# Two transformer layers on one core: ScalarE's norms and casts in another slot of the turn, first stack loads of layer 2 in other slots, the last batch's end in halves

**Profiler page.** How to read it: one execution, slowest core, us unless ns; L and a number is a source line. 1 busy time by engine, 2 the same in 40 slices (tenths; PEclk the granted TensorE clock), 3 DMA queues, 4 the chain that set the end, 5 groups by cost and what they waited for, 6 DMA issues and landing times.

```text
span 606.8 us, 9505 instructions
## 1 busy us (share of the span) xinstructions
PE 521.1 (86%) x3190; PEld 283.7 (47%) x3190; DVE 408.4 (67%) x1200; ACT 315.7 (52%) x590; POOL 202.8 (33%) x269
## 2 busy tenths in 40 slices
PE   7888889977899688989979898998898998998872
PEld 3432334433443244555545555454575546643641
DVE  6699787776689766875765667477566863554463
ACT  2466675776666575566655455434426442654321
POOL 5423552364246332553363414313014000410101
PEclk8999999998999899999998899789998998999988
DMA  5454542131224731137425533342023200000000
GB/s 132 148 151 125 143 134 73 41 112 57 90 95 150 174 71 71 71 88 135 107 65 123 121 89 92 67 89 53 10 45 71 47 8 1 19 2 0 2 18 17
DMA packets 29656, 47.17 MB, mean 78 GB/s; under 512 B 4632, under 2 KB 15128, under 8 KB 29096
## 3 DMA queue, kind: packets, MB, share of 16 engines
q1 hardware_dynamic: 28480, 45.72, 28.9%
q10 hardware_dynamic: 1128, 0.85, 0.7%
HBM read 27.22 MB, written 18.87 MB: 76 GB/s over the span
## 4 chain that ended last, share of the span: by engine, by line
PE 53%; DVE 24%; ACT 11%; issue 6%; POOL 4%; DMA 1%; POOLq 0%; DVEq 0%; ACTq 0%
PE ps L604 11%; PE ps L557 10%; PE ps L676 7%; DVE ps L1212 6%; PE ps L524 6%; PE ps L807 3%; PE ps L522 3%; PE ps L551 2%; DVE NM L1202 2%; DVE terms L1318 2%; PE ps L542 2%; ACT xn L975 2%; DVE KS L1476 2%; DVE stats L1186 2%; PE ps L727 2%
## 5 line engine op out<-in xcount | busy, mean ns | idle before, releaser
L836 ACT ACTIVATE PG<-ps 128x512 f32<-128x512 f32 x320 | 179.3, 597 | 150.4 <-PE ps L557 97.2
L1212 DVE CUSTOM_DVE_ANT_0 ps<-ps,below 128x512 f32<-128x512 f32 (+1 forms) x256 | 158.1, 636 | 73.5 <-PE ps L524 37.9
L557 PE MATMUL ps<-QS,K 128*128 128x512 f32 x320 | 120.5, 462 | 6.1 <-ACT PG L836 6.1
L604 PE MATMUL ps<-PG,V 128*32 128x512 f32 (+3 forms) x1024 | 97.9, 456 | 2.1 <-DVE ON L1259 1.1
L524 PE MATMUL ps<-K,QS 96*128 96x256 f32 (+3 forms) x256 | 76.8, 352 | 8.4 <-DVE NM L1212 8.4
L1202 DVE TENSOR_REDUCE NM<-ps 128x2 f32<-128x512 f32 (+1 forms) x96 | 65.8, 692 | 26.0 <-PE ps L542 22.7
L557 PEld LDWEIGHTS ps<-QS,K 128*128 128x128 f32 x320 | 57.0, 200 | 48.6 <-issue 22.8
L522 PE MATMUL ps<-KS,QS 96*128 96x256 bf16 (+3 forms) x256 | 65.5, 307 | 12.8 <-DVE NM L1212 11.4
L551 PE MATMUL ps<-QS,KS 128*128 128x128 bf16 (+3 forms) x256 | 62.9, 307 | 9.2 <-ACT PG L836 6.5
L1049 POOL TENSOR_TENSOR rstd<-ve,half 128x4 f32<-128x4 f32 x20 | 20.4, 1019 | 130.8 <-DVE ve L1194 102.9
L1155 POOL TENSOR_SCALAR_AFFINE_SELECT PG<-PG 128x512 f32<-128x512 f32 x64 | 40.4, 653 | 57.8 <-ACT PG L836 57.2
(11 more groups left out here) (162 smaller groups left out, 678.6 us busy)
## 6 DMA issues: line engine op xcount, KB each, us to landing
scr<-QC SPq DMA_DIRECT2D x24, 512.0 KB, 2.8
QS<-scr SPq DMA_DIRECT2D x64, 128.0 KB
scr<-room SPq DMA_DIRECT2D x20, 256.0 KB, 2.6
QS<-scr SPq DMA_DIRECT2D x15, 288.0 KB
KS<-scr SPq DMA_DIRECT2D x15, 288.0 KB
QS<-scr SPq DMA_DIRECT2D x64, 64.0 KB
x<-in_x SPq DMA_DIRECT2D x4, 256.0 KB, 3.1
out_x<-x SPq DMA_DIRECT2D x4, 256.0 KB, 2.3
```

The lines of the kernel that those rows point to most:

```text
L557: mm = pe.matmul(bank.rearrange("p (h q) -> p h q", h=HG), keys[:, SEQ[n] % 2, P * j:P * j + P], QS2[:, heads, P * i:P * i + P], start=(ke ...
L604: mm = pe.matmul(out, v, p, start=(j == 0), stop=(j == NT - 1), skip_group_check=True)
L836: act.activation(PG[:, n % 2, unit_place(LAYER[n], (u + k) % UNITS), :], ps[:, ST0 + (u + k) % 3, :], ACT.Exp, scale=scale).then_inc(exp_d ...
L1212: dve.tensor_tensor_reduce(out=bank[:, 0:w], in0=bank[:, 0:w], in1=below[:, T - w:T], scale=-1.0, scalar=-NEG, op0=ALU.add, op1=ALU.min, a ...
```

**Timings so far.**

| what | us |
|---|---|
| time, median of 3 executions (lowest, highest) | 604.26 (600.18, 611.01) |
| profiled execution: its time, its span | 608.54, 606.8 |
| TensorE busy (matmuls), VectorE, ScalarE, GpSimd | 521.1, 408.4, 315.7, 202.8 |
| exponential of a 128x512 tile on ScalarE, mean | 0.597 |
| one 128x128 affine of a norm on ScalarE, median | 0.48 |
| one VectorE product of a 128x512 tile in the experts (lines 1476, 1483, 1494) | 0.69 to 0.70 |
| chain of waits, from the first gate product of batch 3 to the end of the last expert's down projection | 577.09 to 597.31 |
| chain of waits, from there to the end of the span | 597.31 to 606.8 |

**Reference program.**

```python
x = x + layernorm(attn(layernorm(x)))                 # layer 1: 16 heads of 8, causal, rotary embedding
x = x + layernorm(ffn(layernorm(x)))                  # layer 2, as below

def ffn(x):                                           # 16 heads of 64 = 32 plain + 32 rotary channels
    x = x + attention_latent(rmsnorm(x, w_ln1))       # keys and values from a latent of 16 channels
    xn = rmsnorm(x, w_ln2)
    comb = top2_of_8(softmax(xn @ Wgate + expert_bias))   # renormalised weights of the two best experts
    routed = sum_e comb[:, e] * (silu(xn @ Wg[e]) * (xn @ Wu[e])) @ Wd[e]
    shared = (silu(xn @ sWg) * (xn @ sWu)) @ sWd
    return x + shared + routed
```

**Change tried.** Four things change. In the plan, `ln1n`, `lna` and `lnb` (affines on ScalarE) go from the second slot to the third, and `x2T`, `parts1`, `parts1b`, `latv` and a few others move by a slot. Layer 2's four stack loads of batch 0 go from every second slot of turns 12 and 13 to the third slot of turns 12, 13, 14 and 15. Batch 1's expert stages move by a slot or a part of one. In the end after the last turn, the down projection of batch 2 is issued in five parts around batch 3's output projection, `fin` of batch 2 comes later, the router's two steps follow each other, and batch 3's residual sum, its second norm, its last sum and its final norm are done in halves: two of four row tiles as soon as TensorE has them (the others go into a second PSUM bank), and half of the affines on VectorE. The output of batch 3 is stored in two DMAs, and GpSimd no longer adds it.

```diff
 # the plan, in part: (turn, slot)
-    plan += prep1(2, ((1, 0), (1, 1), (1, 2), (2, 0), (2, 0), (2, 1), (3, 1), (3, 2)))
+    plan += prep1(2, ((1, 0), (1, 2), (1, 3), (2, 0), (2, 0), (2, 2), (3, 0), (3, 1)))
...
-    plan += row(0, ((5, 1), "o1T", 0), ((5, 3), "o1y", 0), ((7, 0), "o1y2", 0), ((7, 1), "lna", 0), ((8, 0), "lna2", 0),
-                ((8, 1), "lnb", 0), ((8, 2), "x2T", 0), ((9, 0), "qabs", 0), ((9, 0), "kst", 0), ((9, 0), "latv", 0),
-                ((9, 1), "kst2", 0), ((9, 1), "qabs", 1))
+    plan += row(0, ((5, 1), "o1T", 0), ((5, 3), "o1y", 0), ((7, 0), "o1y2", 0), ((7, 2), "lna", 0), ((8, 0), "lna2", 0),
+                ((8, 2), "lnb", 0), ((8, 3), "x2T", 0), ((9, 0), "qabs", 0), ((9, 0), "kst", 0),
+                ((9, 1), "kst2", 0), ((9, 1), "qabs", 1), ((9, 2), "latv", 0))
...
-    plan += row(0, ((12, 0), "load2", 0), ((12, 2), "load2", 1), ((13, 0), "load2", 2), ((13, 2), "load2", 3))
+    plan += row(0, ((12, 2), "load2", 0), ((13, 2), "load2", 1), ((14, 2), "load2", 2), ((15, 2), "load2", 3))
...
-    plan += row(3, ((33, 1), "o2T", 0), ((33, 1), "o2y", 0)) + row(2, ((33, 1), "y3", 0))
-    plan += row(3, ((33, 1), "rms2", 0), ((33, 1), "x3T", 0), ((33, 1), "logit", 0)) + row(2, ((33, 1), "fin", 0))
-    plan += [(33, 2, name, 3, part) for name, part in (
-        ("route", 0), ("shared", 0), ("route2", 0), ("pairA", 0), ("pairA", 1), ("combT", 0), ("pairA", 2), ("y3part", 0),
-        ("pairB", 0), ("y3part", 1), ("pairB", 1), ("pairA", 3), ("y3part", 2), ("pairB", 2), ("y3part", 3), ("pairB", 3),
-        ("y3part", 4), ("y3", 0), ("fin", 0))]
+    plan += [(33, 1, name, b, part) for name, b, part in (
+        ("y3part", 2, 0), ("o2T", 3, 0), ("y3part", 2, 1), ("o2y", 3, 0), ("y3part", 2, 2), ("y3part", 2, 3), ("y3part", 2, 4),
+        ("y3", 2, 0), ("rms2", 3, 0), ("x3T", 3, 0), ("logit", 3, 0))]
+    plan += [(33, 2, name, b, part) for name, b, part in (
+        ("route", 3, 0), ("route2", 3, 0), ("shared", 3, 0), ("pairA", 3, 0), ("pairA", 3, 1), ("combT", 3, 0), ("fin", 2, 0),
+        ("pairA", 3, 2), ("pairB", 3, 0), ("pairA", 3, 3), ("pairB", 3, 1), ("y3part", 3, 0), ("pairB", 3, 2), ("y3part", 3, 1),
+        ("pairB", 3, 3), ("y3part", 3, 2), ("y3part", 3, 3), ("y3part", 3, 4), ("y3", 3, 0), ("fin", 3, 0))]
 # SyncE, fin of batch 3
+                    for lo in (2, 0):
+                        sp.wait_ge(last_out[lo // 2], 1)
+                        sp.dma_start(out_seq[b][:, lo:lo + 2], xs[b][:, lo:lo + 2, :]).then_inc(out_sent, 16)
 # ScalarE, batch 3: the affines of rms2 and fin on two row tiles of four
-                affine(xn, hres[b], rstd[2], None).then_inc(xn_ready, 1)
+                affine(xn, hres[b], rstd[2], None, range(2) if b == B - 1 else range(NT)).then_inc(xn_ready, 1)
...
 # VectorE, batch 3
+            def last_sum(dst, first, u, ready, k):
+                for t in (0, 2):
+                    if t == 0:
+                        dve.wait_ge(ready, 1)
+                    else:
+                        full(u)
+                    y = ps[:, BK_O if t else bank_of(u), :].rearrange("p (t c) -> p t c", t=NT)
+                    dve.tensor_tensor(dst[:, t:t + 2, :], first[:, t:t + 2, :], y[:, t:t + 2, :], ALU.add).then_inc(last_added, 1)
+                    dve.wait_ge(last_added, 2 * k + t // 2 + 1)
+                    for s in (t, t + 1):
+                        last = dve.bn_stats(stats[:, s, :], dst[:, s, :])
+                step(last)
+            def rms2(b, _):
+                if b == B - 1:
+                    dve.wait_ge(scale_ready, SCALE_OF["rms2", b])
+                    dve.wait_ge(bank_full, TURN_OF[TILE0["rms2", b] - 1] + 1)
+                    for t in range(2, NT):
+                        last = dve.tensor_scalar(xn[:, t, :], hres[b][:, t, :], rstd[2][:, t:t + 1], None, ALU.mult)
+                    last.then_inc(last_xn, 1)
+            def fin(b, _):
+                if b == B - 1:
+                    dve.wait_ge(scale_ready, SCALE_OF["fin", b])
+                    for t in range(2, NT):
+                        last = dve.scalar_tensor_tensor(out=y_c[:, t, :], in0=y_c[:, t, :], scalar=rstd[3][:, t:t + 1],
+                                                        in1=xs[b][:, t, :], op0=ALU.mult, op1=ALU.add)
+                    last.then_inc(last_half, 1)
+                    dve.wait_ge(last_half, 1)
+                    for t in range(2, NT):
+                        last = dve.tensor_scalar(xs[b][:, t, :], y_c[:, t, :], nmean[3][:, t:t + 1], None, ALU.add)
+                    last.then_inc(last_out[1], 1)
+                    dve.wait_ge(yc_normed, b + 1)
+                    dve.tensor_tensor(xs[b][:, 0:2, :], xs[b][:, 0:2, :], y_c[:, 0:2, :], ALU.add).then_inc(last_out[0], 1)
```

More of the change, by code:

```diff
@@ L105, in beside @@
     plan += [(1, 1, "clear2", 0, 0), (-1, 3, "erow", 0, 0)]
-    plan += prep1(2, ((1, 0), (1, 1), (1, 2), (2, 0), (2, 0), (2, 1), (3, 1), (3, 2)))
+    plan += prep1(2, ((1, 0), (1, 2), (1, 3), (2, 0), (2, 0), (2, 2), (3, 0), (3, 1)))
     plan += row(2, ((4, 3), "v1", 0), ((8, 2), "v1c", 0))
     plan += [(5 + g, 0, "load1", 2, g) for g in range(G)]
-    plan += prep1(3, ((5, 0), (5, 1), (5, 2), (6, 0), (6, 0), (6, 1), (7, 1), (7, 2)))
+    plan += prep1(3, ((5, 0), (5, 2), (5, 3), (6, 0), (6, 0), (6, 2), (7, 0), (7, 1)))
     plan += row(3, ((8, 3), "v1", 0), ((12, 2), "v1c", 0))
     plan += [(9 + g, 0, "load1", 3, g) for g in range(G)]
-    plan += row(0, ((5, 1), "o1T", 0), ((5, 3), "o1y", 0), ((7, 0), "o1y2", 0), ((7, 1), "lna", 0), ((8, 0), "lna2", 0),
-                ((8, 1), "lnb", 0), ((8, 2), "x2T", 0), ((9, 0), "qabs", 0), ((9, 0), "kst", 0), ((9, 0), "latv", 0),
-                ((9, 1), "kst2", 0), ((9, 1), "qabs", 1))
+    plan += row(0, ((5, 1), "o1T", 0), ((5, 3), "o1y", 0), ((7, 0), "o1y2", 0), ((7, 2), "lna", 0), ((8, 0), "lna2", 0),
+                ((8, 2), "lnb", 0), ((8, 3), "x2T", 0), ((9, 0), "qabs", 0), ((9, 0), "kst", 0),
+                ((9, 1), "kst2", 0), ((9, 1), "qabs", 1), ((9, 2), "latv", 0))
     plan += rope(0, 0, ((10, 0), (10, 1), (10, 2))) + rope(0, 2, ((11, 0), (11, 1), (11, 2)))
-    plan += row(0, ((12, 0), "load2", 0), ((12, 2), "load2", 1), ((13, 0), "load2", 2), ((13, 2), "load2", 3))
-    plan += row(1, ((9, 1), "o1T", 0), ((10, 1), "o1y", 0), ((12, 0), "o1y2", 0), ((12, 1), "lna", 0), ((13, 0), "lna2", 0),
-                ((13, 1), "lnb", 0), ((13, 2), "x2T", 0), ((14, 0), "qabs", 0), ((14, 0), "kst", 0), ((14, 0), "latv", 0),
-                ((14, 1), "kst2", 0), ((14, 1), "qabs", 1))
+    plan += row(0, ((12, 2), "load2", 0), ((13, 2), "load2", 1), ((14, 2), "load2", 2), ((15, 2), "load2", 3))
+    plan += row(1, ((9, 1), "o1T", 0), ((10, 1), "o1y", 0), ((12, 0), "o1y2", 0), ((12, 2), "lna", 0), ((13, 0), "lna2", 0),
+                ((13, 2), "lnb", 0), ((13, 3), "x2T", 0), ((14, 0), "qabs", 0), ((14, 0), "kst", 0),
+                ((14, 1), "kst2", 0), ((14, 1), "qabs", 1), ((14, 2), "latv", 0))
     plan += rope(1, 0, ((15, 0), (15, 1), (15, 2))) + rope(1, 2, ((16, 0), (16, 1), (16, 2)))
@@ L124, in beside @@
     plan += row(2, ((13, 1), "o1T", 0), ((13, 3), "o1y", 0), ((16, 1), "o1y2", 0), ((16, 2), "lna", 0), ((17, 0), "lna2", 0),
-                ((17, 1), "lnb", 0), ((17, 2), "x2T", 0), ((18, 0), "qabs", 0), ((18, 2), "qabs", 1))
+                ((17, 2), "lnb", 0), ((17, 3), "x2T", 0), ((18, 0), "qabs", 0), ((18, 2), "qabs", 1))
     plan += rope(2, 0, ((19, 0), (19, 1), (19, 2))) + rope(2, 2, ((20, 0), (20, 1), (20, 2)))
-    plan += row(2, ((20, 1), "kst", 0), ((20, 2), "kst2", 0), ((20, 2), "latv", 0))
+    plan += row(2, ((20, 1), "kst", 0), ((21, 0), "kst2", 0), ((20, 2), "latv", 0))
     plan += [(21 + g, 0, "load2", 2, g) for g in range(G)]
-    plan += row(3, ((17, 0), "o1T", 0), ((17, 1), "o1y", 0), ((18, 1), "o1y2", 0), ((18, 2), "lna", 0), ((19, 1), "lna2", 0),
-                ((19, 2), "lnb", 0), ((20, 3), "x2T", 0), ((21, 0), "qabs", 0), ((21, 1), "qabs", 1))
+    plan += experts(0, 21, (1, 5, 6, 7, 8, 9, 10, 12, 14, 16, 15, 15, 17, 17, 18, 18, 19, 19, 21))
+    plan += row(3, ((17, 1), "o1T", 0), ((17, 2), "o1y", 0), ((18, 1), "o1y2", 0), ((18, 2), "lna", 0), ((19, 1), "lna2", 0),
+                ((20, 0), "lnb", 0), ((20, 3), "x2T", 0), ((21, 1), "qabs", 0), ((21, 1), "qabs", 1))
     plan += rope(3, 0, ((22, 0), (22, 1), (22, 2))) + rope(3, 2, ((23, 0), (23, 1), (23, 2)))
@@ L134, in beside @@
     plan += [(17, 0, "experts_in", 0, 0)]
-    plan += experts(0, 21, (1, 5, 6, 7, 8, 9, 10, 12, 14, 16, 15, 15, 17, 17, 18, 18, 19, 19, 21))
-    plan += experts(1, 25, (1, 4, 5, 6, 7, 8, 8, 9, 9, 10, 10, 11, 12, 12, 13, 13, 14, 15, 17))
-    two = experts(2, 29, (0, 1, 3, 4, 5, 6, 6, 7, 7, 8, 9, 10, 10, 11, 11, 12, 13, 14, 14))
+    plan += experts(1, 25, (1, 4, 5, 7, 8, 9, 9, 10, 10, 11, 11, 12, 12, 13, 13, 14, 14, 15, 17))
+    two = experts(2, 29, (1, 2, 3, 4, 5, 6, 6, 7, 7, 8, 9, 10, 10, 11, 11, 12, 13, 14, 14))
```

(59 more changed lines are left out.)

**Effect.** Faster: a run takes 4.1% less time than it did.

The changed kernel takes 578.22 us (median of 4, 575.97 to 579.1) and the kernel before 602.94 us (median of 4). The ratio is 0.9585, with a 95% interval from 0.9534 to 0.9635: 4.2% faster, about 25 us.

A forecast was written before the change was run, and what follows sets the result against it. TensorE was taken to set the pace in the turns, a serial chain in the end. From 604.3 us, 5 us net for the turns and 7.5 us for the end leave 591.8; 593 us was forecast, range 584 to 602.

The forecast's parts named there:

- the change can give back, in the turns, only the time in which TensorE stands still: In the turns: TensorE is busy most of each turn, so only its standstills can be recovered; 5 us net.
- a third of 13.3 us of TensorE's waits for ScalarE: In the turns: of 6.8 us waiting for normed tiles and 6.5 us for exponentials queued behind norms, a third returns.
- 2 us for new stalls: In the turns: 2 us taken off because the fourth slot now has three exponentials, the second affines and the cast.
- statistics that have one slot more to arrive: In the turns: ScalarE's norms come one slot later, so their statistics have more time; no size of its own.
- The 2.5 us for the stack loads: In the turns: TensorE's one wait for the row maxima, whose DMA stands behind batch 0's stack loads, returns 2.5 us.
- The 7.5 us for the end: After the turns: the serial chain shortens by 5 us up to the last down projection and 2.5 us after it.
- batch 2's down projection and affines move into waits ahead of batch 3's gates: In the end: 4.87 us of TensorE and 1.25 us of affines move into waits, part of the 5 us.
- the projections between the down projections overlap with VectorE's products: In batch 3's gates, 20.2 us long: 3.36 us of projections overlap with some seventeen VectorE products, part of the 5 us.
- half of the last sum and of its statistics is done early: After the last down projection: half of the 0.70 us sum and 0.88 us of statistics, part of the 2.5 us.
- The way to a slower kernel: TensorE waits 2.2 us at some twelve moved norms, 26 us, and the end gains nothing: about 625 us; chance 0.04.

**Why the prediction missed.**

It forecast 593 us with a range of 584 to 602; the time is 578.22 us, so the size was wrong and the direction right. The main cause of the 25 us is the move of ScalarE's norms and casts, with the stages that follow them, to later slots of the turn. With these slots alone put back the changed kernel took 599.32 us, 21.1 us more; with them alone on the kernel before it took 588.99 us instead of 605.56. They pay twice: TensorE stands still less (61.3 us of the turns before, 50.1 us after), and its clock stays at 2.4 GHz for all but 3.4 us of them instead of 34.1 us.

- **That the change can give back, in the turns, only the time in which TensorE stands still: this step failed.** In the turns before, nine of the eleven longest standstills (1.45 to 3.79 us) had a stretch at half clock at their end or within 2 us of it. The turns before held 34.1 us at half clock, after 3.4 us. What that costs was measured by itself: 14 added waits in the changed kernel took 630.98 us when TensorE stood still in them, with 51.2 us of the turns at half clock, and 615.65 us when it was kept busy in them, with none. 15.3 / 51.2 is 0.30 us per microsecond at half clock. In 16 executions of the kernel before, whose spans and granted clocks give 32 to 53 us at half clock, a fitted line gives 0.42 us. By these rates the 30.7 us that the change removed are worth 9 to 13 us, an estimate, of the 24.5 us that the turns gave (end of the turns at 535.48 us instead of 560.00). The other 12 to 15 us are shorter waits; TensorE's idle time in the turns fell by 11.2 us and its busy time by 13.3 us (472.7 to 459.4), with 21 of 2962 matmul records missing in the trace after, whose time counts as idle. The clock row of the profile before has many dips in the turns; the prediction gave them no price.
- The Trainium skill's page "TensorE: Matmul & The Clock Gate" says in Part 1, "The HAM clock gate", that "the default state is throttled, and activity releases the throttle"; the idle and the filled waits agree (51.2 us at half clock against none). The same page of the Trainium skill, under "Terms", puts the penalty at the throttled time times (1 - K/N), which at half clock is half of that time. Here the measured 0.30 to 0.42 is less, and the measurement decides. A plausible reason is that other engines set part of the pace in those stretches, which was not tried.
- **That a third of 13.3 us of TensorE's waits for ScalarE (for normed tiles and for layer 1's exponentials) comes back, less 2 us for new stalls: mis-sized.** The term also left out 6.1 us of waits for layer 2's exponentials. The three waits for ScalarE fell from 19.4 to 4.9 us, and 3.7 us of new ones (for the cast) came: 10.8 us net instead of about 2.4. With the old slots put back they were 21.0 us, that is 12.4 us more than the 8.6 us of the change; with 27.3 us more at half clock, at 0.30, another 8.2 us: 20.6 of the 21.1 us measured, an estimate. The two traces agree: with the old slots the turns are 23.2 us longer, 12.7 us of it idle and 10.5 us busy time of TensorE.
- The mechanism that the prediction gave for it, statistics that have one slot more to arrive, was right. With the old slots ScalarE stood 3.32 us for GpSimd's scales at batch 2's norm, and three exponentials that had their scores stayed behind it; TensorE then stood 3.77 us, and the clock was 0.50 for the next 3.3 us. One slot later the norm starts without a wait. The Trainium skill's page "TensorE: Matmul & The Clock Gate" says under "Architectural detail" that ScalarE's queue is strictly first in, first out; the trace agrees, since the exponentials start only behind the norm, which is 3.32 us late.
- **The 2.5 us for the stack loads: right in kind, its size not settled.** The wait of TensorE for the row maxima is gone after and comes back, at 1.8 us, with the old loads; that kernel took 581.78 us, 3.6 us more, with overlapping intervals and 13.7 us of the turns at half clock instead of 3.4.
- **The 7.5 us for the end: near by the traces (6.3 us), but partly by luck, and not confirmed by its own run.** It is 4.8 us up to the end of the last down projection (37.3 to 32.5 us from the last `OT` copy; 5 forecast) and 1.4 us behind it (9.5 to 8.1 us; 2.5 forecast). That batch 2's down projection and affines move into waits ahead of batch 3's gates failed: 3.77 of 4.87 us of the projection stayed on the chain. VectorE's half of batch 3's norm waits for batch 2's last sum, so that half of the tile is ready only at 547.4 us, and the router's products then ran at half clock (1.88 us instead of 1.06). They start 13.2 us after the last `OT` copy, against 12.7 us before, so this part of the end gave nothing. That the projections between the down projections overlap with VectorE's products (fifteen, not the seventeen counted) came: from the router's products to the end of the last down projection it is 19.3 instead of 24.6 us, and VectorE's idle gaps of 2.01, 1.58, 1.56 and 1.32 us between its products are gone but for one of 0.95 us. This gain alone makes up the 5 us, so the agreement is in part luck.
- Behind the last down projection, that half of the last sum and of its statistics is done early failed: both halves start after it and take 1.80 us with their statistics, against 1.60 us before. The 1.4 us come from the shorter affines and add.
- The new end alone, on the kernel before, took 601.52 us against 605.56, with an interval of the ratio that includes no change; by the ratio that is 1.7 us, at most 4.2. Yet the end is, in all six traces with the new one, 40.4 to 41.0 us long, and 46.8 and 49.7 us in the two with the old one. Why the whole time shows less stays open.
- **The way to a slower kernel did not come.** The fourth slot's load made new waits of 3.7 us in all, not one of 2.2 us at each of twelve norms.

The expert stages' new slots were not run alone, and the parts do not add up exactly: 21.1 us for the norms' slots and 3.6 us for the stack loads already make the 25 us measured, which leaves nothing for the end, while the norms' slots alone give 16.6 us, which leaves 8 us for the rest. So the parts depend on each other.

**What to carry to other kernels.**

Where TensorE sets the pace, read the granted clock beside its waits: removing a standstill like those here (1.5 to 3.8 us) can return its length and some of what the half clock behind it costs. On an engine that runs in order, place work that waits for a long chain of statistics so late that its inputs are there, and in a slot that has the least urgent work behind it. Where a wait cannot be moved, it is worth measuring whether useless products in it pay, as the filled waits did against the idle ones here.

**What was not expected of the hardware.**

A standstill does not always bring the clock down. Of the eleven longest in the turns before (1.45 to 3.79 us) nine were followed by half clock, of the seven longest after the change (1.43 to 2.37 us) one. Nor is it the length alone: with the norms' old slots two waits for VectorE of 1.51 and 1.43 us, at about 505 and 521 us, were followed by half clock, and the same two waits of the changed kernel, at about 485 and 499 us, were not. So a part of the half clock that the change removed went without its standstill going; what decides it stays open. The changed kernel's wait of 1.77 us at 147 us was followed by no drop, while with the old stack loads the same wait of 1.77 us, 0.3 us earlier, was followed by a stretch at 1.2 GHz; with filled waits even one of 2.38 us was followed by none. And filling 14 waits with 140 products, of 2.32 us for ten, left the program 15.3 us faster than leaving TensorE idle in them.
